# A graph-attention kernel: the centre part of the outputs moves from a VectorE add into the contraction

## The chip, the cores and the metric

The kernel runs on one core of one Trainium2 chip. The time is that of one launch on the device, in microseconds (us). Five engines run side by side: TensorE (PE; its weight loads are shown as PEld), VectorE (DVE), ScalarE (ACT), GpSimd (POOL) and SyncE (SP), which only issues DMAs. They are kept in order by semaphores.

## The reference

Eight images of 32 features x 512 points go through two layers of the same kind. For each point four orders of the points (two Morton, two Hilbert curves) each give a window of K = 10 neighbours. A row of the attention input holds, for each neighbour, the centre's features and the difference to the centre; attention over the 10 neighbours runs in heads of 32 columns, and a linear map and a convolution follow. Cut to what matters here:

```python
center = feats[:, :, None, :]
gf = concatenate([broadcast_to(center, (B, N, k, C)), neigh - center], axis=-1)   # 4 orders, stacked
qh = x16.reshape(B * N, k, nheads, headdim)
scores = einsum('bihd,bjhd->bhij', qh, qh) / sqrt(headdim)
attn = softmax(scores, axis=-1)
out = einsum('bhij,bjhd->bihd', attn, qh)          # attn sums to one: the centre columns pass through
fused = out @ W_lin.T + b_lin
h = einsum('oc,bnkc->bonk', W_conv, fused)
h = lrelu(instance_norm(h, (2, 3)))                # mean and variance over points and neighbours
feats1 = h.max(axis=-1)                            # maximum over the 10 neighbours
```

Layer 0 gives 32 outputs, layer 1 gives 64. A third convolution, an attention with sigmoid scores and a feed-forward block of width 512 follow.

## The kernel before

**Ranks.** Up to about 105 us the kernel computes the keys of the four orders and each point's rank, by comparing all keys with each other.

**Passes.** The main part has four passes: `PASSES` = (images 0 to 3, layer 0), (images 4 to 7, layer 0), then the same two for layer 1. A pass p works on BH = 4 images at once and has STEPS = 43 steps of G = 12 points, that is 120 rows (point, neighbour). Passes 0 to 3 start at 135, 244, 360 and 471 us. Each engine has its own `step`, and `behind(stage, p, t - lag, ...)` says how many steps behind the first stage a stage runs. The stages of one step are these:

- `form_x` (GpSimd, L647): the differences neighbour minus centre of the next step, fp16
- `scores` (TensorE, L1120 and L1128): mask, then 8 matmuls; `score_max` (VectorE, L1506); `shift` (TensorE, L1136) subtracts the maximum; `exponentials` (ScalarE, L859)
- `exp_sum` (VectorE, L1510), `exp_factor` (VectorE, L1517, a reciprocal), `normalise` (GpSimd, L665)
- `turn` (TensorE, L1148): transposes of the weights; `factors` (ScalarE, L867) copies them to SBUF as `atT`, 84 rows (4 heads x a span of 21 points)
- `products` (TensorE, L1160): value rows times weights into PSUM. The values of a step come from DRAM by `window_in` (SP, L531), four slots ahead
- `output_add` (VectorE, L1530): products plus the centre part `z`, spread over the 10 neighbours, to `ys` in SBUF; `output_stats` (L1538) and `output_max` (L1543) read `ys`

**The next pass is prepared beside this one.** `spare_work` puts part j of `prepare` behind step 7 + j, 33 parts in all. At parts 1 and 2 (4 and 5 for the second half of layer 1's outputs) TensorE makes the centre part (`centre`, L925 and L927), which ScalarE copies to `z` with the bias (L761). At steps 6 to 21 of passes 0 and 1 VectorE makes the one-hot tables (`one_hots`, L1398, four an instruction group) with which TensorE sorts the features (L916); these are the sorting steps, in which `exp_factor` goes last. Pass 2 sorts for pass 3 with tables read back from DRAM. ScalarE copies the sorted features out of PSUM; VectorE makes their low parts (L1410). From part 21 on TensorE makes the value rows in units of 128 positions (`unit`, L974); `unit_taken` (ScalarE, L752) copies a unit to a staging buffer and stores it to DRAM from ScalarE's queue. There are 5 units for layer 0, 10 for layer 1, and two staging buffers in turn, `fT` and `cen32`.

**SP's queue** works in its written order: at each step the value window of that step, and in steps 29 to 36 of passes 0 to 2 also two loads of a masked head (`heads_in`, L405), 16 in all. Below, steps 29 to 39 are called the loading stage.

## Time and profile before

| | us |
|---|---|
| median of 3 runs (639.55 to 645.85) | 645.09 |
| the profiled execution | 643.92 |
| its span | 642.1 |
| PE, busy in the span | 506.6 (79%) |
| DVE | 514.7 (80%) |
| ACT | 347.9 (54%) |
| POOL | 381.9 (59%) |
| mean granted TensorE clock | 0.912 |

The four passes take 108.6, 116.1, 111.0 and 120.9 us, first score maximum to first score maximum. No engine is full over the whole span; which one leads changes with the stretch. In a profile row, the idle time in brackets is that of the engine just before the row, and behind the arrow stands what ended it. Durations of neighbours on one engine overlap, so what an instruction takes of its engine is read from one start to the next.

### The profile page before, as it was taken

The page shows a single profiled execution, that of the slowest core. Times are in us where ns is not written, and L with a number is a line of the kernel's source. Part 1 is how long each engine was busy: PE and PEld are TensorE (multiplying, and loading weights), DVE is VectorE, ACT ScalarE, POOL GpSimd, SP SyncE. Part 2 cuts the span into 40 slices and gives each one's busy share as a digit, 9 for nine tenths or more (in the row PEclk, how much of TensorE's full clock was granted, in tenths as well). Part 3 has the DMA queues.
Part 4 walks back from the last instruction along what each step waited for, and adds up shares of the span by engine and source line. Part 5 has one row for each costly group of instructions (what it writes and reads, how often), then busy time and mean ns, then how long its engine had stood idle before and what let it go on. Part 6 is the DMA issues. An engine that isn't in the chain of part 4 may idle for free.

```text
span 642.1 us, 15852 instructions
## 1 busy us (share of the span) xinstructions
PE 506.6 (79%) x5255; PEld 317.7 (49%) x5260; DVE 514.7 (80%) x1721; ACT 347.9 (54%) x741; POOL 381.9 (59%) x453
## 2 busy tenths in 40 slices
PE   1867774658778978887897989999797888888967
PEld 1622331234344645444475555567564556555646
DVE  6886599949998668999765797897689789889851
ACT  7459894834665635444554465555444553644241
POOL 9330595155558768555776866786575977765000
PEclk9989996969999989899899889999886968978978
DMA  3101651133643540120045375716515411111000
GB/s 81 26 1 23 160 94 35 41 88 104 226 179 149 109 66 25 39 58 15 14 104 130 118 222 175 212 44 148 116 40 163 141 41 34 40 31 31 7 0 34
DMA packets 45353, 53.96 MB, mean 84 GB/s; under 512 B 8032, under 2 KB 34984, under 8 KB 45248
## 3 DMA queue, kind: packets, MB, share of 16 engines
q1 hardware_dynamic: 36108, 46.68, 27.0%
q10 hardware_dynamic: 8320, 6.19, 3.1%
q8 instruction: 42, 0.69, 0.5%
q0 software_dynamic: 848, 0.11, 0.2%
q14 instruction: 35, 0.29, 0.1%
HBM read 29.74 MB, written 15.56 MB: 71 GB/s over the span
## 4 chain that ended last, share of the span: by engine, by line
POOL 39%; issue 20%; DVE 14%; PE 10%; DMA 9%; SPq 4%; ACT 2%; POOLq 0%; ACTq 0%; DVEq 0%
POOL xq L647 20%; POOL at L665 16%; DMA value_scratch<-cen 5%; DVE arena L1377 4%; DVE arena L1398 2%; PE bank L1148 2%; SPq L405 2%; PE bank L1128 2%; DMA arena<-split_scratch 1%; PE bank L983 1%; PE bank L1160 1%; PE bank L1120 1%; PE bank L990 1%; POOL arena L682 1%; DMA chunk_scratch<-ys 1%
## 5 line engine op out<-in xcount | busy, mean ns | idle before, releaser
L665 POOL TENSOR_TENSOR at<-ex,rs 120x336 f32<-120x336 f32 x172 | 131.5, 765 | 142.6 <-DVE rs L1517 142.1
L647 POOL TENSOR_TENSOR xq<-arena 128x480 f16<-128x480 f32 x172 | 181.0, 1053 | 25.7 <-ACT arena L735 20.3
L859 ACT ACTIVATE ex<-bank 120x336 f32<-120x336 f32 x172 | 77.4, 450 | 179.2 <-PE bank L1136 88.4
L1506 DVE TENSOR_REDUCE mx<-bank 120x16 bf16<-120x336 f32 x172 | 84.9, 494 | 79.4 <-PE bank L1128 78.3
L1148 PE MATMUL bank<-ident,at 120*84 120x120 f32 x688 | 112.2, 290 | 36.5 <-POOL at L665 35.1
L1148 PEld LDWEIGHTS bank<-ident,at 120*84 120x84 f32 x688 | 74.6, 130 | 73.0 <-POOL at L665 66.3
L867 ACT COPY atT<-bank 84x480 f32<-84x480 f32 x172 | 95.1, 553 | 26.9 <-PE bank L1148 25.7
L1160 PE MATMUL bank<-atT,val 84*32 84x120 f32 (+1 forms) x1376 | 98.1, 297 | 6.6 <-ACT atT L867 3.4
L1128 PE MATMUL bank<-arena,xq 128*128 128x84 f16 x1376 | 92.3, 216 | 11.9 <-DMA arena<-arena 5.6
L1128 PEld LDWEIGHTS bank<-arena,xq 128*128 128x128 f16 x1376 | 79.3, 105 | 29.3 <-POOL xq L647 12.1
L1510 DVE TENSOR_REDUCE sm<-ex 120x16 f32<-120x336 f32 x172 | 84.7, 492 | 0.0
L1160 PEld LDWEIGHTS bank<-atT,val 84*32 84x32 f32 (+1 forms) x1376 | 53.3, 131 | 41.3 <-issue 35.4
L1120 PE MATMUL bank<-inner_mask,rows_ind 128*128 128x336 bf16 x168 | 57.8, 344 | 16.6 <-ACT ex L859 15.9
L836 ACT ACTIVATE bank<-bank 128x512 f32<-128x512 f32 x96 | 55.6, 579 | 9.6 <-PE bank L1079 9.6
L1079 PE MATMUL bank<-arena 128*128 (+1 forms) x187 | 47.3, 401 | 16.6 <-ACT bank L836 12.3
L1538 DVE BATCH_NORM_STATS2 bst<-ys 128x6 f32<-128x120 f32 (+1 forms) x258 | 59.0, 257 | 1.2
L1398 DVE TENSOR_SCALAR arena<-iota,ranks 128x512 f16<-128x512 f16 x192 | 59.3, 374 | 0.2 <-DVE ranks L1384 0.2
L1136 PE MATMUL bank<-mx,neg_ident 120*128 120x336 bf16 x172 | 58.4, 339 | 1.1 <-DVE mx L1506 1.1
L1530 DVE TENSOR_TENSOR ys<-bank,z 128x120 f32<-128x120 f32 (+1 forms) x172 | 57.3, 333 | 0.3 <-PE bank L1160 0.3
L1543 DVE TENSOR_REDUCE ymax<-ys 128x12 f32<-128x120 f32 (+1 forms) x172 | 55.5, 322 | 0.0
L916 PE MATMUL bank<-arena,fT 128*32 128x512 f16 x512 | 41.7, 402 | 12.6 <-DVE arena L1398 12.5
L622 POOL TENSOR_SCALAR arena<-arena,own 128x512 f32<-128x512 f32 x32 | 33.0, 1047 | 29.1 <-DMA arena<-split_scratch 29.1
(200 smaller groups left out, 660.1 us busy)
## 6 DMA issues: line engine op xcount, KB each, us to landing
perm_scratch<-arena SPq DMA_DIRECT2D x16, 512.0 KB, 3.3
arena<-perm_scratch SPq DMA_DIRECT2D x16, 512.0 KB, 7.9
val<-value_scratch SPq DMA_DIRECT2D x86, 84.0 KB
arena<-split_scratch SPq DMA_DIRECT2D x8, 512.0 KB, 5.5
val<-value_scratch SPq DMA_DIRECT2D x86, 42.0 KB
arena<-arena SPq DMA_DIRECT2D x48, 66.0 KB
value_scratch<-fT ACTq DMA_DIRECT2D x11, 256.0 KB, 4.7
value_scratch<-cen ACTq DMA_DIRECT2D x11, 256.0 KB, 5.1
```

The costliest lines, as they stand in the source:

```text
L647: ins = g.tensor_tensor(out, src, cen, ALU.subtract)
L665: g.tensor_tensor(by_head(at[0:ROWS, k, :]), by_head(ex[0:ROWS, k, :]), spread(heads(rs[0:ROWS, k, :]), SPAN), ALU.mult).then_inc(S["a_rea ...
L859: nc.scalar.activation(ex[0:ROWS, k, :], bank[k][0:ROWS, 0:BH * COLS], ACT.Exp, scale=HEAD_SCALE)\
L867: nc.scalar.copy(atT[:, k, :], bank[2 + k][0:COLS, 0:BH * ROWS]).then_inc(S["aT_sb"], 1)
L1120: nc.tensor.matmul(sc, rows_ind[:, :], msk, start=True, stop=False, skip_group_check=True)
L1128: ins = nc.tensor.matmul(sc[:, COLS * b:COLS * b + COLS], xq[:, k, ROWS * b:ROWS * b + 128], keys[par][:, b, a, :, G * t:G * t + SPAN], st ...
L1148: ins = nc.tensor.transpose(bank[2 + k][0:COLS, ROWS * b:ROWS * b + ROWS], at[0:ROWS, k, COLS * b:COLS * b + COLS], ident[0:ROWS, 0:ROWS])
L1160: ins = nc.tensor.matmul(bank[Y_BANK[k]][r:r + O, c:c + ROWS], val[:, s % SLOTS, O * b:O * b + O], atT[:, k, ROWS * b:ROWS * b + ROWS], st ...
L1398: ins = v.tensor_scalar(perm[:, n % 8, m, :], iota[:, :], ranks[:, r:r + 1], None, ALU.is_equal)
L1506: v.tensor_reduce(heads(mx[0:ROWS, k, :]), score_columns(k), AX.X, ALU.max).then_inc(S["mx_done"], 1)
L1510: v.tensor_reduce(heads(sm[0:ROWS, k, :]), by_head(ex[0:ROWS, k, :]), AX.X, ALU.add).then_inc(S["sum_done"], 1)
L1538: v.bn_stats(bst[:, g, bass.ds(t, 1), :], ys[:, k, ROWS * g:ROWS * g + real])
```

## The change

Three things are changed together.

1. The centre part becomes rows of the contraction. `value_dram` gets a fifth block beside the four heads, which holds the transposed centre part with its bias; a value window carries 105 rows instead of 84, and 21 constant rows of `atT` (`c_points`) pick the point. `output_add`, `ys` and `z` go. Statistics and maximum read the bank of the products, and the products of a step wait for `ymax_done` of two steps before, where they waited for `ys_done`. `centre` has features and weights exchanged, so that its result is transposed, and gets a matmul for the bias ahead of it. ScalarE copies the result to `zT` and stores it.
2. Four staging buffers for the value rows instead of two.
3. The low part of the sorted features is PSUM minus high part, in two instructions, where it was SBUF minus high part in one. The sort of image b + 2 waits for the low part of image b.

```diff
@@ constants, tensors
+        "c_points": np.tile(np.pad(ind, ((0, SPAN - G), (0, 0))), (1, BH)).astype(np.float32),
+        "c_zero": np.zeros((16, BH * max(OUTS)), np.float32),
-        value_dram = [nc.dram_tensor(f"value_scratch{q}", (HEADS, SW, BH * OUTS[PASSES[q][1]]), F32, kind="Internal").ap()
+        value_dram = [nc.dram_tensor(f"value_scratch{q}", (HEADS + 1, SW, BH * OUTS[PASSES[q][1]]), F32, kind="Internal").ap()
-        bias = [sb(f"bias{l}", [128, 1], F32) for l in range(2)]
+        bias = [sb(f"bias{l}", [1, 128], F32) for l in range(2)]
+        ones = sb("ones", [1, 128], F32)
-        z = sb("z", [128, 2, 2, NPAD], F32)
+        zT = sb("zT", [128, 2, 512], F32)
-        atT = sb("atT", [COLS, 2, BH * ROWS], F32)
+        atT = sb("atT", [COLS + SPAN, 2, BH * ROWS], F32)
-        val = sb("val", [COLS, SLOTS, BH * 64], F32)
-        ys = sb("ys", [128, 2, 2 * ROWS], F32)
+        val = sb("val", [COLS + SPAN, SLOTS, BH * 64], F32)
+        stage = sb("stage", [128, 2, 512], F32)
-            return vst[v if v < UNITS[0] else v % 2]
+            return vst[v] if v < UNITS[0] else (vst[0], vst[1], stage[:, 0, :], stage[:, 1, :])[v % 4]
@@ window_in
+                if t == 0:
+                    if p == 0:
+                        sp.wait_ge(S["z_pad"], 16 * len(PASSES))
+                    for g in range(PASSES[p][1] + 1):
+                        sp.wait_ge(S[f"z_out{g}"], 16 * z_rounds(p + 1, g))
@@ gpsimd, at the start
-            g.memset(z[:, :, :, N:NPAD], 0.0).then_inc(S["zeroed"], 1)
+            for k in range(2):
+                pool.dma_start(atT[COLS:COLS + SPAN, k, :], d["c_points"]).then_inc(S["masks"], 16)
+            for q in range(len(PASSES)):
+                w = BH * OUTS[PASSES[q][1]]
+                pool.dma_start(value_dram[q][HEADS, N:N + 16, :], d["c_zero"][:, 0:w]).then_inc(S["z_pad"], 16)
...
+                if k == 0:
+                    g.memset(s_hl[:, :, 1, 0:LEFT], 0.0)
+                    g.memset(s_hl[:, :, 1, LEFT + N + 4:SW], 0.0)
@@ scalar, unit_taken and z_out
-                        act.wait_ge(S[f"unit_out{v % 2}"], stored(v))
+                        act.wait_ge(S[f"unit_out{v % 4}"], stored(v))
...
-                    past(act, q, "ys_done")
-                    nc.scalar.activation(z[:, par, g, 0:N], bank[7][:, :], ACT.Identity, bias=bias[l][:, 0:1])\
-                        .then_inc(S["z_ready"], 1)
+                    if z_rounds(q, g):
+                        act.wait_ge(S[f"z_out{g}"], 16 * z_rounds(q, g))
+                    nc.scalar.copy(zT[:, g, :], bank[7][:, :]).then_inc(S["z_ready"], 1)
+                    act.wait_ge(S["z_ready"], Z_BEFORE[q] + g + 1)
+                    tiles = NT // (l + 1)
+                    rows = value_dram[q][HEADS, 128 * tiles * g:128 * tiles * (g + 1), :]
+                    nc.scalar.dma_start(rows.rearrange("(a p) c -> p a c", p=128),
+                                        zT[:, g, :].rearrange("p (a c) -> p a c", a=tiles)).then_inc(S[f"z_out{g}"], 16)
@@ tensor
+                        pe.wait_ge(S["sorted_low"], BH * q + b - 1)
...
                 def centre(g, part):
-                    w = slice(128 * g, 128 * g + 128)
+
+                    tiles, w = NT // (l + 1), BH * OUTS[l]
                     if part == 0:
-                        nc.tensor.matmul(bank[7][:, :], wcen[l][:, w], cen32[:, :], start=True, stop=False)
-                    else:
-                        nc.tensor.matmul(bank[7][:, :], wdif[l][:, w], F, start=False, stop=True).then_inc(S["z_psum"], 1)
+                        nc.tensor.matmul(bank[7][:, :], ones[:, :], window(bias[l][:, :], 0, [[0, 4], [1, 128]]),
+                                         start=True, stop=False, skip_group_check=True)
+                    for i in range(tiles):
+                        n = slice(128 * (tiles * g + i), 128 * (tiles * g + i) + 128)
+                        f, weights = ((cen32[:, n], wcen[l]), (F[:, n], wdif[l]))[part]
+                        ins = nc.tensor.matmul(bank[7][:, w * i:w * i + w], f, weights[:, :], start=False, stop=part == 1,
+                                               skip_group_check=True)
+                    if part == 1:
+                        ins.then_inc(S["z_psum"], 1)
...
-                freed(pe, s, "ys_done")
+                freed(pe, s, "ymax_done")
@@ vector
-                        v.tensor_tensor(s_hl[:, b, 1, :], Sx[par][:, b, :], s_hl[:, b, 0, :], ALU.subtract)\
+                        psum, end = bank[SORT_BANK[b % 2]], LEFT + N
+                        v.tensor_tensor(s_hl[:, b, 1, LEFT:end], psum[:, :], s_hl[:, b, 0, LEFT:end], ALU.subtract)
+                        v.tensor_tensor(s_hl[:, b, 1, end:end + 4], window(psum[:, :], N - 1, [[0, 4]]),
+                                        s_hl[:, b, 0, end:end + 4], ALU.subtract)\
                             .then_inc(S["sorted_low"], 1)
...
-            def output_add(p, t, k):
...
             def output_stats(p, t, k):
-                dve.wait_ge(S["ys_done"], STEPS * p + t + 1)
+                dve.wait_ge(S["y_psum"], STEPS * p + t + 1)
...
-                    v.bn_stats(bst[:, g, bass.ds(t, 1), :], ys[:, k, ROWS * g:ROWS * g + real])
+                    v.bn_stats(bst[:, g, bass.ds(t, 1), :], bank[Y_BANK[k]][:, ROWS * g:ROWS * g + real])
...
-                v.tensor_reduce(ymax_of(p)[:, :, bass.ds(G * t, G)], by_point(ys[:, k, 0:ROWS * (l + 1)], l),
+                v.tensor_reduce(ymax_of(p)[:, :, bass.ds(G * t, G)], by_point(bank[Y_BANK[k]][:, 0:ROWS * (l + 1)], l),
```

VectorE in a sorting step with a low part, before: maximum over scores, add, statistics, maximum over neighbours, exponent sum, low part, one-hot tables, reciprocal.

```order
L1506 TENSOR_REDUCE mx<-bank 120x16 [waits shifted,sc_ready]
L1530 TENSOR_TENSOR ys<-bank,z 128x120 [waits ymax_done,y_psum]
L1538 BN_STATS bst<-ys 128x6 [waits ys_done]
L1543 TENSOR_REDUCE ymax<-ys 128x12
L1510 TENSOR_REDUCE sm<-ex 120x16 [waits e_ready]
L1410 TENSOR_TENSOR arena<-arena 128x528 [waits sorted_sb]
L1398 TENSOR_SCALAR arena<-iota,ranks 128x512 [waits perm_out5,sorted_psum]
L1398 TENSOR_SCALAR arena<-iota,ranks 128x512 x3
L1517 RECIPROCAL rs<-sm 120x16 [waits a_ready,sum_done]
```

The same step in the changed kernel (its lines have other numbers).

```order
L1541 TENSOR_REDUCE mx<-bank 120x16 [waits shifted,sc_ready]
L1561 BN_STATS bst<-bank 128x6 [waits y_psum]
L1566 TENSOR_REDUCE ymax<-bank 128x12
L1545 TENSOR_REDUCE sm<-ex 120x16 [waits e_ready]
L1443 TENSOR_TENSOR arena<-bank,arena 128x512 [waits sorted_sb]
L1444 TENSOR_TENSOR arena<-bank,arena 128x4
L1430 TENSOR_SCALAR arena<-iota,ranks 128x512 [waits perm_out5,sorted_psum]
L1430 TENSOR_SCALAR arena<-iota,ranks 128x512 x3
L1552 RECIPROCAL rs<-sm 120x16 [waits a_ready,sum_done]
```

The add is gone and the statistics wait for the products alone; in the other steps, not shown, the reciprocal now stands directly behind the exponent sum.

TensorE at the first centre matmul of pass 2's preparation (for layer 1), before.

```order
L1148 MATMUL bank<-ident,at 84x120 x3
L1160 MATMUL bank<-atT,val 64x120 [waits ys_done,value_in2,aT_sb]
L1160 MATMUL bank<-atT,val 64x120 x3
L925 MATMUL bank<-cen,wcen 128x512 [waits cen_done]
L1120 MATMUL bank<-inner_mask,rows_ind 128x336 [waits e_ready]
```

And in the changed kernel.

```order
L1179 MATMUL bank<-ident,at 84x120 x3
L1191 MATMUL bank<-atT,val 64x120 [waits ymax_done,value_in2,aT_sb]
L1191 MATMUL bank<-atT,val 64x120 x3
L950 MATMUL bank<-bias,ones 128x512 [waits cen_done]
L955 MATMUL bank<-wcen,cen 128x256 x2
L1151 MATMUL bank<-inner_mask,rows_ind 128x336 [waits e_ready]
```

A matmul of 512 columns for the bias stands ahead, one of 512 columns is now two of 256 (four of 128 in layer 0), and the products wait for `ymax_done`.

## Rows read from the trace of the kernel before

**Rows 1.** Busy time of each engine by stretch: stretch, length, PE, PEld, DVE, ACT, POOL

```profile
255.80:305.40 49.60, 39.47 (x458) 21.16 (x452) 48.97 (x167) 23.12 (x46) 27.61 (x32) 0.97 0.14 38
378.80:428.80 50.00, 48.81 (x581) 29.12 (x580) 43.61 (x145) 26.66 (x56) 36.47 (x41) 1.00 0.54 156
470.90:591.90 121.00, 101.56 (x966) 68.94 (x963) 105.15 (x329) 61.10 (x115) 87.96 (x93) 0.83 0.22 67
```

**Rows 2.** Timeline of VectorE, a sorting step of pass 1: start, duration, instruction

```profile
290.18 0.44 DVE L1506 TENSOR_REDUCE mx<-bank 120x16 bf16<-120x336 f32 x1
290.54 0.26 DVE L1530 TENSOR_TENSOR ys<-bank,z 128x120 f32<-128x120 f32 x1
290.83 0.29 DVE L1538 BATCH_NORM_STATS2 bst<-ys 128x6 f32<-128x120 f32 x1
...
293.10 0.44 DVE L1506 TENSOR_REDUCE mx<-bank 120x16 bf16<-120x336 f32 x1
```

**Rows 3.** Timeline of three engines, plain steps of pass 3 (layer 1)

```profile
546.17 0.50 DVE L1506 TENSOR_REDUCE mx<-bank 120x16 bf16<-120x336 f32 x1
...
546.58 0.49 DVE L1510 TENSOR_REDUCE sm<-ex 120x16 f32<-120x336 f32 x1
546.99 0.40 DVE L1530 TENSOR_TENSOR ys<-bank,z 128x240 f32<-128x240 f32 x1
...
547.30 0.24 DVE L1517 RECIPROCAL rs<-sm 120x16 f32<-120x16 f32 x1
...
547.62 0.75 POOL L665 TENSOR_TENSOR at<-ex,rs 120x336 f32<-120x336 f32 x1 [0.21 <-DVE rs L1517]
...
547.81 0.38 DVE L1543 TENSOR_REDUCE ymax<-ys 128x24 f32<-128x240 f32 x1
...
548.34 1.03 POOL L647 TENSOR_TENSOR xq<-arena 128x480 f16<-128x480 f32 x1
548.43 0.61 PE L1148 MATMUL bank<-ident,at 120*84 120x120 f32 x4
...
548.97 0.63 PE L1160 MATMUL bank<-atT,val 84*64 84x120 f32 x8
...
550.24 0.51 DVE L1506 TENSOR_REDUCE mx<-bank 120x16 bf16<-120x336 f32 x1
```

**Rows 4.** Timeline of TensorE at centre matmuls, passes 0 and 1, and VectorE behind

```profile
153.28 0.51 PE L1128 MATMUL bank<-arena,xq 128*128 128x84 f16 x8
...
154.19 0.44 DVE L1506 TENSOR_REDUCE mx<-bank 120x16 bf16<-120x336 f32 x1
...
271.97 1.13 PE L925 MATMUL bank<-cen,wcen 128*128 128x512 f32 x2
273.03 0.62 PE L916 MATMUL bank<-arena,fT 128*32 128x512 f16 x8
```

**Rows 5.** Timeline at low parts: of the transposed and of the sorted features

```profile
155.64 0.68 DVE L1318 TENSOR_TENSOR fT<-bank,fT 128x512 f16<-128x512 f32 x1
...
418.83 0.83 DVE L1410 TENSOR_TENSOR arena<-arena 128x528 f16<-128x528 f32 x1
...
419.05 1.49 POOL L647 TENSOR_TENSOR xq<-arena 128x480 f16<-128x480 f32 x1
```

**Rows 6.** Timeline of SP's queue and TensorE, loading stage of pass 1

```profile
324.90 1.49 SPq L405 DMA_DIRECT2D arena<-arena  x2
...
327.10 3.11 SPq L405 DMA_DIRECT2D arena<-arena  x2
...
350.78 2.42 SPq L531 DMA_DIRECT2D val<-value_scratch  x3
...
351.03 0.63 PE L1160 MATMUL bank<-atT,val 84*32 84x120 f32 x8 [2.48 <-issue]
```

**Rows 7.** Waits: engine line <- what it waited for: us in total, times, longest

```profile
ACT cen L752 <- DMA value_scratch<-cen: 14.5, 9, 2.0
PE bank L1079 <- DVE fT L1318: 3.6, 1, 3.6
```

42 lines of the change are left out of this document (17 added, 25 removed), and 2 rows, old and new, of the table S.

## The prediction

> **What bounds the kernel now.** I read the table of stretches first, because the four passes are limited by different things. Pass 1 while its features are sorted, 255.8 to 305.4 us: VectorE is busy 48.97 of 49.60 us, the others are not. Pass 2 in the same phase takes its one-hot tables from DRAM, and there TensorE leads: 48.81 of 50.00 us. Pass 3 as a whole has no full engine: VectorE 105.15 of 121.00 us, GpSimd 87.96 [rows 1]. So a VectorE instruction that goes is worth its full time in the sorting steps of passes 0 and 1 and less elsewhere.
>
> Second, the timeline of VectorE in one sorting step. Score maximum to score maximum is 2.92 us without a gap. What an instruction occupies is the distance to the next start, not its duration: the add begins at 290.54, the statistics at 290.83, so it holds VectorE for 0.29 us, of which the wait for its own result is a part: the next start lies 0.03 after its end [rows 2].
>
> Third, a plain step of layer 1 on three engines. Here no engine is full; a ring goes round once in two steps: maximum (546.17), exponent sum (546.58), add (546.99), reciprocal (547.30), normalise on GpSimd (547.62), transposes (548.43), products (548.97), the next scores, and the maximum at 550.24. That is 4.07 us, 2.03 us a step [rows 3].
>
> **The change, edit by edit.** The sum is made against the profiled execution's own 643.9 us (span 642.1); the median of the runs shown is 645.1, so it is 1.2 us below it.
>
> *The add goes, sorting steps.* There are 16 in each of passes 0 and 1. The statistics now read PSUM behind the maximum and wait for products that are a step old. 0.29 us each [rows 2]. Four of the 32 are decided by TensorE (next edit): 28 x 0.29 = **-8.1**.
>
> *The bias matmul.* Each group of the centre part gets a matmul of 512 fp32 columns ahead of it. The nearest row is the centre matmul itself: two passes from 271.97 to 273.03, 1.06 us [rows 4]. Cutting the rest into 128 or 256 columns keeps the number of columns, so I take nothing for it. Six such matmuls: one before the sort, where TensorE waits 3.6 us for VectorE right behind it [rows 7], costs nothing. Pass 0: scores end at 153.79, the maximum starts at 154.19, so 0.4 is covered and 0.65 shows [rows 4]. Pass 1 has two, with little slack, 1.0 each. Pass 2 has two where TensorE is the full engine: 2.1. Together **+4.7**; between 0 (all covered) and 5 x 1.06 = 5.3.
>
> *The add goes, other steps.* The reciprocal now stands right behind the sum and must wait for it: 0.49 + 0.03 = 0.52 instead of the 0.41 between their neighbours' starts, 0.11 lost. Layer 1: the add held 0.31 [rows 3], so 0.20 is won once in a ring of two steps, 0.10 a step. Layer 0: some 0.19 less 0.11, 0.04 a step; 25 such steps give **-0.9**. Pass 3: 43 steps and 5 of drain; 0.10 where the ring leads, 0.20 where VectorE does, 0 where GpSimd's extra work does. I take 0.10, nearest to the plain steps: **-5.0** (0 to -9.6). Pass 2 in its sorting phase: TensorE is idle only 1.2 of 50 us [rows 1], so **-1.2** and no more.
>
> *The new wait.* Products now wait for the maximum over neighbours of two steps before, instead of the add. At 548.97 the products start; that maximum ended at 548.19 [rows 3]. It must lose 0.78 us first. In a plain step it cannot: the transposes ahead of the products wait for a normalise whose reciprocal stands just ahead of it on VectorE. In a sorting step it stands before the one-hot tables. Nothing. The sort's new wait for the low part of two images before lies three steps back on VectorE: nothing.
>
> *Low parts from PSUM.* One subtraction of 0.83 us becomes one of the form of the transposed features' low part, 0.68 us, and one of 4 elements [rows 5]; 16 of each. The 0.15 saved and the small instruction (0.06 to 0.24) cancel. But beside the old one at 418.83 GpSimd's difference takes 1.49 us, where it takes 1.03 in other steps [rows 3, 5]. Two of the four in each pass fall in plain steps; in passes 0 and 1 that is four times up to 0.46. I take **-0.6**, between +1 and -2. The Trainium skill (SBUF — State Buffer, Who interferes with whom) says that a tensor_tensor with both inputs in SBUF contends with GpSimd's reads for a shared port pair, and one input is now in PSUM. By that rule the trace agrees with 1.49 against 1.03, and all of the 4 x 0.46 would come back.
>
> *Four staging buffers.* They take away ScalarE's waits for its own stores: 14.5 us in 9 waits [rows 7]. These lie in the loading stage, steps 29 to 39 of a pass. There the SP queue is full: in pass 1 it issues 16 head loads and 8 value windows back to back from 324.90 to 350.78, each window behind two head loads, which take up to 3.1 us for two [rows 6]. TensorE's products at 351.03 had waited 2.48 us with ScalarE's part long done, and the window that they read was issued in that queue. So TensorE would reach that point earlier and wait there longer: I cost the buffers at **0**, and what hides them is the queue. If that cover were gone, pass 1 and 2 could give some 3 us each. Windows now carry 105 rows for 84. In that stage two head loads (8 partitions x 4 images x 2 parts each) and one window are 212 packets a step, to be 233. If only the window's share slows by a quarter, that is a quarter of some 0.6 us in 8 steps, 1.3 us a pass; the queue may also not feel it. **+1.0** for three passes, between 0 and +8 (10% of 26 us in each).
>
> *Others.* Six more DMAs and two memsets on GpSimd stand before its waits of the start; the store of the centre part costs ScalarE an issue in steps that it does not lead; the first windows wait for it, and it was issued before the ranks were counted. Nothing, at most +0.5.
>
> Sum: -8.1 + 4.7 - 0.9 - 5.0 - 1.2 - 0.6 + 1.0 = -10.1; 643.9 - 10.1 = **633.8, said as 634 us**, 1.7% under the median.
>
> **The rivals.**
>
> 1. *The loading stage falls behind (slower).* Place: head loads and value windows at steps 29 to 36 of passes 0 to 2. For it: the queue is already without a gap and products already wait for its windows [rows 6]. Price: 10% more packets, 2.6 us a pass, and up to four stores of 256 KB in flight beside them instead of two. If each step of that stage goes from 3.2 us (25.9 / 8) to 4.2, it is 8 us a pass, 24 in all, less the 10 of the forecast with its 1.0 put back: 643.9 - 11.1 + 24 = 657; half of that effect 645. It turns the sign from 11.1 / 3 = 3.7 us a pass on. Against it: ScalarE hands over one unit a step in any case, and what is sent earlier is out of the way later. For over 651: 0.08.
>
> 2. *Reads of PSUM cost VectorE more.* Statistics and maximum now read PSUM, two instructions in layer 0, three in layer 1. The maximum over scores, a PSUM read of 336, takes 0.44 in one row and 0.50 in another [rows 2, 3]. If each moved read cost that 0.06 more, sorting steps lose 32 x 0.12 = 3.8, pass 3 up to 43 x 0.18 = 7.7: with two thirds of these 642. Against it: the exponent sum, the same size from SBUF, takes 0.49, not less [rows 3]. The Trainium skill (VectorE: DVE Perf Modes, The TRN2 errata) has 120 fixed cycles for PSUM to SBUF and 58 for SBUF to SBUF; by it each moved read would cost 65 ns more. By that rule 0.44 should be longer than 0.49, and the trace does not agree. Chance 0.10.
>
> 3. *The saving drowns in the ring.* Pass 3 gives 1, the sorting steps become led by TensorE's sort (39.47 us busy in 16 steps, 2.5 a step, against 2.62 to be reached [rows 1]), the bias costs all 5.3: 641. Chance 0.17.
>
> 4. *The buffers pay, and the bias is hidden.* The loading stage gets 2 to 3 us shorter in passes 1 and 2, TensorE covers half of the bias: 634 - 5 - 2.4 = 626 or so. For it: ScalarE's 14.5 us [rows 7]. Chance 0.13.
>
> 5. *The new wait holds the products.* If they lost the 0.78 us, it would be some 0.3 in half of the plain steps, 12 us: 646. Chance 0.05.
>
> Forecast as worked out: 0.47, its own range 628 to 639.
>
> **The numbers.** Runs of this kernel lie within 6 us, so about 1% is what a measurement can tell from no change; faster by over 1% means under 638.6. Most of the forecast (0.44) and rival 4 (0.13) and a part of rivals 2 and 3 (0.06) lie there: 0.63. Within 1%: 0.27. Slower: 0.10, rival 1 and a tail of 2 and 5. The range that leaves out 2 in 10 is 623 to 644.
>
> **What would show it.** Sorting steps of passes 0 and 1: maximum to maximum 2.62 us instead of 2.92, VectorE still full. The steps at 8 and 9 of pass 0 and 8, 9, 11 and 12 of pass 1 and 2: a bias matmul of 1.06 us, and VectorE idle behind it. Plain steps of layer 1: 1.93 instead of 2.03. Waits of ScalarE for its stores gone, the gap of TensorE before the products at steps 33 to 39 longer, and the loading stage as long as before. Products should not wait for the maximum over neighbours. I am wrong if the loading stage changes by over 3 us in a pass, if statistics or maximum from PSUM hold VectorE over 0.1 us longer than they did, or if pass 3 changes by under 1 or over 9 us.

## The result: 1.4% faster, as forecast, with one term of the sum worth nothing and another too small

| | before | changed |
|---|---|---|
| median, us | 642.57 (4 runs, 639.55 to 645.85) | 635.34 (4 runs, 631.75 to 636.89) |
| the profiled execution, us | 643.92 | 636.79 |
| its span, us | 642.1 | 635.0 |
| mean granted TensorE clock | 0.912 | 0.933 |

The ratio is 0.986, 95% interval 0.981 to 0.991. The forecast was 634. The passes, from first score maximum to first score maximum (the last to the end of its last maximum), went from 108.6, 116.1, 111.0, 120.9 us to 112.4, 116.5, 107.7, 115.2: the first got 3.8 us **slower**, though half of the forecast's largest term lay in it, the second stood still, the last two won 3.2 and 5.7. The stretch behind the last pass won 2.6.

From the page of the changed kernel, all four engines, and the one-hot tables (line, engine, operation, count, busy us, mean ns of one):

```profile
PE 500.4 (79%) x5307; PEld 319.5 (50%) x5312; DVE 484.8 (76%) x1566; ACT 346.9 (55%) x741; POOL 380.9 (60%) x460
L1430 DVE TENSOR_SCALAR arena<-iota,ranks 128x512 f16<-128x512 f16 x192 | 65.0, 406 | 0.0
```

VectorE has 30 us less to do (514.7 before). But a one-hot table, which the change does not touch, takes 406 ns in the mean, for 374 before on the same page (59.3 us for 192).

The table of stretches of the changed kernel: the 16 sorting steps of pass 1, pass 2 while it sorts, pass 3 (columns as in [rows 1]; the third number from the end is the granted clock):

```profile
259.40:311.70 52.30, 44.77 (x472) 24.95 (x472) 46.85 (x154) 23.10 (x46) 27.71 (x32) 0.90 0.17 49
382.60:428.00 45.40, 45.21 (x536) 28.15 (x534) 34.16 (x114) 22.43 (x48) 30.77 (x36) 1.00 0.62 188
472.10:587.30 115.20, 94.73 (x965) 65.24 (x964) 95.59 (x288) 60.92 (x115) 88.48 (x94) 0.90 0.26 78
```

The sorting steps of pass 1 take 52.3 us, 2.7 more than before, and VectorE is no longer full in them (it was, 48.97 of 49.60 [rows 1]). Pass 2 is TensorE's as before.

**The sorting step.** Timeline of VectorE and GpSimd in the changed kernel, the step that answers to [rows 2]:

```profile
296.82 0.24 DVE L1552 RECIPROCAL rs<-sm 120x16 f32<-120x16 f32 x1
296.98 0.44 DVE L1541 TENSOR_REDUCE mx<-bank 120x16 bf16<-120x336 f32 x1
...
297.14 0.75 POOL L683 TENSOR_TENSOR at<-ex,rs 120x336 f32<-120x336 f32 x1 [1.18 <-DVE rs L1552]
297.34 0.27 DVE L1561 BATCH_NORM_STATS2 bst<-bank 128x6 f32<-128x120 f32 x1
297.53 0.26 DVE L1566 TENSOR_REDUCE ymax<-bank 128x12 f32<-128x120 f32 x1
297.71 0.49 DVE L1545 TENSOR_REDUCE sm<-ex 120x16 f32<-120x336 f32 x1
297.85 1.03 POOL L665 TENSOR_TENSOR xq<-arena 128x480 f16<-128x480 f32 x1
...
298.12 1.69 DVE L1430 TENSOR_SCALAR arena<-iota,ranks 128x512 f16<-128x512 f16 x4
...
299.74 0.24 DVE L1552 RECIPROCAL rs<-sm 120x16 f32<-120x16 f32 x1
299.90 0.44 DVE L1541 TENSOR_REDUCE mx<-bank 120x16 bf16<-120x336 f32 x1
```

In the kernel before, in the step of [rows 2]:

```profile
291.05 1.03 POOL L647 TENSOR_TENSOR xq<-arena 128x480 f16<-128x480 f32 x1
...
291.21 0.49 DVE L1510 TENSOR_REDUCE sm<-ex 120x16 f32<-120x336 f32 x1
291.62 1.39 DVE L1398 TENSOR_SCALAR arena<-iota,ranks 128x512 f16<-128x512 f16 x4
```

Maximum to maximum is 2.92 us, as before. The exponent sum starts 0.73 behind the maximum, where it started 1.03 behind it. So the 0.3 of the add are really won there, and the four one-hot tables take 1.69 where they took 1.39: they give exactly that back. One by one (shortest, median and longest in ns), before:

```profile
L1398 DVE TENSOR_SCALAR arena<-iota,ranks x4: 340/340/602, 291.6 to 292.7; 128x512 f16<-128x512 f16 x4
```

and changed:

```profile
L1430 DVE TENSOR_SCALAR arena<-iota,ranks x4: 341/342/904, 298.1 to 299.5; 128x512 f16<-128x512 f16 x4
```

Three tables take 0.34 in both kernels. The first takes 0.60 before and 0.90 now, and ends at 299.03, 0.15 behind the end of GpSimd's difference (297.85 + 1.03 = 298.88); before, it ended at 292.22, 0.14 behind that end at 292.08. This reads as a wait for GpSimd inside the table's own duration, in the old kernel too. The experiments below test it.

**The bias.** TensorE and VectorE at step 8 of pass 0, changed (before: [rows 4]):

```profile
151.16 1.51 PE L950 MATMUL bank<-bias,ones 1*128 1x512 f32 x2 [0.46 <-ACT cen L795]
152.60 2.08 PE L955 MATMUL bank<-wcen,cen 128*128 128x128 f32 x8
154.47 1.01 PE L1179 MATMUL bank<-ident,at 120*84 120x120 f32 x4
...
156.35 0.51 DVE L1541 TENSOR_REDUCE mx<-bank 120x16 bf16<-120x336 f32 x1 [2.67 <-PE bank L1159]
```

The bias pair took 1.51 us, the centre tiles behind it 2.08 where the centre matmul took 1.12 before, the transposes 1.01 for 0.57, and VectorE sat idle 2.67 us. Step 8 took 5.66 us for 2.91. The table of stretches shows what went with it (same columns):

```profile
150.00:151.00 1.00, 0.71 (x15) 0.27 (x11) 1.00 (x5) 0.97 (x2) 0.15 (x1) 1.00 0.01 2
151.00:152.00 1.00, 0.84 (x2) 0.29 (x2) 1.00 (x5) 0.41 (x2) 1.00 (x2) 0.88 0.00 0
152.00:153.00 1.00, 1.00 (x3) 0.40 (x3) 1.00 (x3) 0.14 (x1) 0.58 (x1) 0.50 0.24 69
```

The granted clock is 1.00 up to the bias matmul, 0.88 in the microsecond in which it starts and 0.50 behind it: from 2.4 to 1.2 GHz. It is 0.50 up to 158. In pass 1 the order is another: there the clock fell at 264.4, 2.5 us ahead of the first bias matmul (266.90), and stayed at 1.2 GHz for 10.2 us; step 8 of that pass took 6.49 us for 2.96.

### The profile page after: what moved, and what is told of

Same layout as the page of the kernel before. It is cut to its first block, busy times and chain, and to the rows that moved or that the text cites. A ratio compares the mean times of both kernels' runs of the same rounds, so it can differ in the third digit from the quotient of the medians.

```text
span 635.0 us, 15652 instructions
## 1 busy us (share of the span) xinstructions
PE 500.4 (79%) x5307; PEld 319.5 (50%) x5312; DVE 484.8 (76%) x1566; ACT 346.9 (55%) x741; POOL 380.9 (60%) x460
## 4 chain that ended last, share of the span: by engine, by line
POOL 35%; issue 20%; PE 19%; DVE 16%; SPq 4%; DMA 3%; ACT 2%; POOLq 0%; DVEq 0%; ACTq 0%
POOL xq L665 18%; POOL at L683 14%; DVE arena L1409 4%; PE bank L1179 3%; PE bank L1191 3%; DVE arena L1430 3%; PE bank L1159 2%; PE bank L1005 2%; SPq L411 2%; PE bank L1151 1%; DMA arena<-split_scratch 1%; PE bank L1014 1%; PE bank L1021 1%; ACT atT L890 1%; PE bank L1167 1%
## 5 line engine op out<-in xcount | busy, mean ns | idle before, releaser
L665 POOL TENSOR_TENSOR xq<-arena 128x480 f16<-128x480 f32 x172 | 177.8, 1034 | 26.3 <-ACT arena L753 20.4
L1179 PE MATMUL bank<-ident,at 120*84 120x120 f32 x688 | 108.9, 284 | 29.4 <-POOL at L683 28.9
L890 ACT COPY atT<-bank 84x480 f32<-84x480 f32 x172 | 95.3, 554 | 34.8 <-PE bank L1179 34.1
L1191 PE MATMUL bank<-atT,val 105*32 105x120 f32 (+1 forms) x1376 | 95.2, 292 | 20.0 <-ACT atT L890 13.1
L1159 PE MATMUL bank<-arena,xq 128*128 128x84 f16 x1376 | 89.8, 212 | 11.9 <-DMA arena<-arena 5.6
L1191 PEld LDWEIGHTS bank<-atT,val 105*32 105x32 f32 (+1 forms) x1376 | 51.5, 127 | 54.3 <-issue 34.7
L1430 DVE TENSOR_SCALAR arena<-iota,ranks 128x512 f16<-128x512 f16 x192 | 65.0, 406 | 0.0
L1110 PE MATMUL bank<-arena 128*128 (+1 forms) x187 | 45.2, 387 | 15.8 <-ACT bank L859 13.4
L1561 DVE BATCH_NORM_STATS2 bst<-bank 128x6 f32<-128x120 f32 (+1 forms) x258 | 56.3, 246 | 0.7 <-PE bank L1191 0.5
L1566 DVE TENSOR_REDUCE ymax<-bank 128x12 f32<-128x120 f32 (+1 forms) x172 | 56.1, 326 | 0.0
L1552 DVE RECIPROCAL rs<-sm 120x16 f32<-120x16 f32 x172 | 43.2, 251 | 4.8
```

Source lines behind the costliest of these rows:

```text
L665: ins = g.tensor_tensor(out, src, cen, ALU.subtract)
L890: nc.scalar.copy(atT[0:COLS, k, :], bank[2 + k][0:COLS, 0:BH * ROWS]).then_inc(S["aT_sb"], 1)
L1159: ins = nc.tensor.matmul(sc[:, COLS * b:COLS * b + COLS], xq[:, k, ROWS * b:ROWS * b + 128], keys[par][:, b, a, :, G * t:G * t + SPAN], st ...
L1179: ins = nc.tensor.transpose(bank[2 + k][0:COLS, ROWS * b:ROWS * b + ROWS], at[0:ROWS, k, COLS * b:COLS * b + COLS], ident[0:ROWS, 0:ROWS])
L1191: ins = nc.tensor.matmul(bank[Y_BANK[k]][r:r + O, c:c + ROWS], val[:, s % SLOTS, O * b:O * b + O], atT[:, k, ROWS * b:ROWS * b + ROWS], st ...
L1430: ins = v.tensor_scalar(perm[:, n % 8, m, :], iota[:, :], ranks[:, r:r + 1], None, ALU.is_equal)
```

## The experiments

There are two theories on the sorting step. **P** (port): GpSimd's two instructions of a step, 0.75 + 1.03 = 1.78 us, and VectorE's one-hot tables, 4 instructions in 1.13 us, exclude each other; 2.91 is their sum. **V**: VectorE's own work is the bound, as the prediction had it, and the tables got slower for some other reason. All intervals are those of 95% for the ratio to the kernel before. The experiments are set against 0.986 (0.981 to 0.991) of the changed kernel, which ran only 4 times and in another session, so differences to it below some 0.5% are not settled by the times, but by the steps of the profiles. For e1 to e3 there is a second yardstick: e4 below, the changed kernel with two staging buffers, ran in their session and has 0.991 (0.988 to 0.994). If those buffers are worth nothing, as e10 says, the changed kernel belongs nearer to the slow end of its interval.

### Taking work off GpSimd (e2)

```diff
+                nb = BH // 2 if t > 0 and sorting(p, t - 1) else BH
-                src = window(sx[:, 0, :], G * t, [[SW, BH], [1, G], [1, K]])
+                src = window(sx[:, 0, :], G * t, [[SW, nb], [1, G], [1, K]])
```

> The changed kernel in which GpSimd's difference covers two of four images in the steps that are formed during sorting (32 instructions of 240 elements instead of 480); the other two keep old values, so scores are not the reference's. Nothing is taken off VectorE. Theory P (GpSimd's two instructions and VectorE's one-hot tables exclude each other, 1.78 + 1.13 = 2.91 us): maximum to maximum falls by what the difference gets shorter, from 2.91 to 2.4 to 2.5, where VectorE's own 2.43 stops it; first one-hot 0.34 to 0.45 us instead of 0.90; kernel 13 to 15 us faster than the changed one (about 621). Rival V (VectorE alone is the bound, its one-hots got slower for another reason, such as reads of PSUM beside them): 2.91 stays, kernel unchanged at 635.

Measured: ratio 0.981 (0.977 to 0.985). Maximum to maximum 2.49 us in the plain sorting steps of both passes. Timeline of VectorE and of GpSimd's difference:

```profile
288.87 0.44 DVE L1542 TENSOR_REDUCE mx<-bank 120x16 bf16<-120x336 f32 x1
...
289.74 0.60 POOL L666 TENSOR_TENSOR xq<-arena 128x240 f16<-128x240 f32 x1
290.02 1.26 DVE L1431 TENSOR_SCALAR arena<-iota,ranks 128x512 f16<-128x512 f16 x4
...
291.36 0.44 DVE L1542 TENSOR_REDUCE mx<-bank 120x16 bf16<-120x336 f32 x1
```

The four tables one by one (shortest, median, longest in ns):

```profile
L1431 DVE TENSOR_SCALAR arena<-iota,ranks x4: 340/342/475, 290.0 to 290.9; 128x512 f16<-128x512 f16 x4
```

VectorE's instructions are the same as in the changed kernel, and its step is 0.42 shorter, by the 0.43 that GpSimd's difference lost (1.03 to 0.60). V falls. The 32 sorting steps together took 94.5 us for 102.5 in the changed kernel, 8.0 less: the plain ones are 0.42 shorter each, but steps 15 and 19 of pass 0, with a low part, took 3.94 us for 3.52, which nothing here explains. The 13 to 15 us expected of the total did not come: it shows some 3 (0.981 against 0.986), or 6 to 7 against e4's 0.991. Passes 2 and 3, which this edit does not touch, took 109.5 and 116.0 us here, for 107.7 and 115.2.

### Giving VectorE the add back, in the sorting steps only (e3)

```diff
+            def spare_add(p, t, k):
+                dve.wait_ge(S["y_psum"], STEPS * p + t + 1)
+                v.tensor_tensor(spare[:, k, :], bank[Y_BANK[k]][:, 0:ROWS], spare[:, k, :], ALU.add)
...
+                if late:
+                    behind(spare_add, p, t - 5, 1 - k)
                 behind(output_stats, p, t - 5, 1 - k)
```

> The changed kernel with an add that nothing needs (products plus a spare buffer, 128x120, 0.26 us) put back before the statistics, in the 32 sorting steps only. Theory P: it fits into the time in which the first one-hot table waits for GpSimd, maximum to maximum stays 2.91 to 2.92, kernel unchanged within 1 us (635). Rival V: 0.19 to 0.29 a step, 6 to 9 us slower (641 to 644).

Measured: 636.0 us, ratio 0.991 (0.988 to 0.995). V's 6 to 9 us more would be 0.995 to 1.000 from the changed kernel's 0.986, at the edge of the interval, and 1.000 to 1.005 from e4's 0.991, outside it. The step decides:

```profile
290.88 0.44 DVE L1543 TENSOR_REDUCE mx<-bank 120x16 bf16<-120x336 f32 x1
291.25 0.26 DVE L1561 TENSOR_TENSOR spare<-bank,spare 128x120 f32<-128x120 f32 x1
291.43 0.27 DVE L1567 BATCH_NORM_STATS2 bst<-bank 128x6 f32<-128x120 f32 x1
```

Plain sorting steps stay at 2.91 to 2.92 us with one instruction more. The add held VectorE for 0.18 here, where the statistics do not wait for it; the other 0.11 of the 0.29 [rows 2] had been the wait for its result.

### The same cut in GpSimd's work, in the kernel before (e9)

> The kernel before, with GpSimd's difference covering two of four images in the steps formed during sorting, as in e2; nothing is taken off VectorE, and the scores of the other two images are made from old values. Theory P: the first one-hot table of each step took 0.60 us before, where the others take 0.34, because it waited for GpSimd; with a difference that ends 0.43 us earlier it does not, so maximum to maximum falls by some 0.26, from 2.92 to 2.66, and the kernel by 28 x 0.26 = 7 us, to about 635. Rival V (VectorE was full with its own work, as the prediction read it): 2.92 and 642.

Measured: 636.7 us, ratio 0.990 (0.986 to 0.993), maximum to maximum 2.66 us:

```profile
287.91 0.45 DVE L1507 TENSOR_REDUCE mx<-bank 120x16 bf16<-120x336 f32 x1
...
289.37 1.13 DVE L1399 TENSOR_SCALAR arena<-iota,ranks 128x512 f16<-128x512 f16 x4
...
290.57 0.45 DVE L1507 TENSOR_REDUCE mx<-bank 120x16 bf16<-120x336 f32 x1
```

The four tables one by one:

```profile
L1399 DVE TENSOR_SCALAR arena<-iota,ranks x4: 347/350/350, 289.4 to 290.1; 128x512 f16<-128x512 f16 x4
```

The tables take 1.13 for 1.39, all four alike. Over all 192 tables of a kernel, the longest took 605 ns before, 915 in the changed kernel and 394 in e9. So VectorE was "full" for 48.97 of 49.60 us [rows 1] with 0.26 us a step of waiting inside one instruction. In this kernel 2.66 is VectorE's own work; in the changed one P gives 2.91 and in e2 0.75 + 0.60 + 1.13 = 2.48, where 2.92 and 2.49 were measured. That the sum comes so near has a share of chance in it. The tables never overlap GpSimd's first instruction, which waits for the reciprocal behind them; only the difference and the first table meet, and the ring between the engines, worked out further down, has other links.

The Trainium skill (SBUF — State Buffer, Who interferes with whom) calls this an exclusive lock: a tensor_scalar of VectorE that uses both ports and an instruction of GpSimd share a port pair, whoever issues first holds it for its whole instruction, and the other fully blocks. By that rule, the trace agrees: the first table of the changed kernel starts to be counted at 298.12, with GpSimd's difference under way since 297.85, and ends 0.15 behind GpSimd's end, and its neighbours take 0.34. That it ends 0.15 and not 0.34 behind says that not quite the whole instruction is held back, or that GpSimd's recorded end is late. I had read this section, and used it for the tensor_tensor alone.

### A version that uses it (e6)

```diff
+                nb = BH - 1 if t > 0 and sorting(p, t - 1) else BH
...
+            def last_image(p, t, k):
+                b = BH - 1
+                v.tensor_tensor(xq[:, k, ROWS * b:ROWS * BH].rearrange("p (n i) -> p n i", n=G),
+                                window(Sx[p % 2][:, b, :], G * t, [[1, G], [1, K]]),
+                                window(Frep[p % 2][:, b, :], G * t, [[1, G], [0, K]]), ALU.subtract).then_inc(S["x_dve"], 1)
```

> The changed kernel; in the 32 steps formed while features are sorted, GpSimd forms the differences of three images and VectorE those of the fourth (128x120), between statistics and exponent sum. Theory P (GpSimd's instructions and the one-hot tables exclude each other): GpSimd 0.71 + 0.79, one-hots 1.13, so 2.63; VectorE 2.43 + 0.2 = 2.63: maximum to maximum 2.63 to 2.70 instead of 2.91, 6 to 9 us less, about 627. Rival V (VectorE's own work is the bound): 2.91 + 0.2, 6 us slower, 641.

Measured: 635.1 us, ratio 0.989 (0.985 to 0.993): no gain to be seen over the changed kernel. Maximum to maximum went from 2.91 to 2.75, half of what was expected: three images take GpSimd 0.86 us, not 0.79, and 0.75 + 0.86 + 1.13 = 2.74 is what P gives with that. Rival V, which had 6 us more, is out again. The 32 sorting steps took 101.3 us, 1.1 less than in the changed kernel: the plain ones won 0.17 each, the four with a low part lost part of it again (3.26 us for 3.02 in pass 1), and step 6 of each pass took 0.6 more. Passes 2 and 3, untouched, took 109.1 and 118.3 us for 107.7 and 115.2.

### The bias (e1, e5, e7)

e1 leaves out the bias matmul; a bias that is the same for every point and neighbour of a channel is subtracted again with the mean.

```diff
-                    if part == 0:
-                        nc.tensor.matmul(bank[7][:, :], ones[:, :], window(bias[l][:, :], 0, [[0, 4], [1, 128]]),
-                                         start=True, stop=False, skip_group_check=True)
...
-                        ins = nc.tensor.matmul(bank[7][:, w * i:w * i + w], f, weights[:, :], start=False, stop=part == 1,
+                        ins = nc.tensor.matmul(bank[7][:, w * i:w * i + w], f, weights[:, :], start=part == 0, stop=part == 1,
```

> The changed kernel without the six bias matmuls; the first centre matmul of each tile starts the accumulation. The bias is the same for all points and neighbours of a channel, and the normalisation that follows subtracts the mean, so it is only left out of numbers that cancel it. Theory A (the bias matmul and the clock fall behind it make the long steps 8): step 8 of passes 0 and 1 falls from 5.66 and 6.49 us to 3.5 to 4.5, the granted clock stays at full speed there, the kernel is 4 to 8 us faster than the changed one (about 629). Theory B (cutting the centre matmul into four tiles of 128 columns makes them): steps 8 stay above 5, the kernel gains 1 to 2 us.

Measured: 628.6 us, ratio 0.979 (0.975 to 0.982). Step 8 of passes 0 and 1 took 2.92 and 2.96 us. That is theory A; theory B is out by one row, the four tiles of 128 columns, two passes each, at full clock:

```profile
151.90 1.16 PE L952 MATMUL bank<-wcen,cen 128*128 128x128 f32 x8 [0.45 <-ACT cen L795]
```

against 1.13 for one of 512 columns [rows 4]. More than the bias is gone here, against what the expectation says: in this form the flag that starts an accumulation stands at every tile, and the centre's first product is lost in all tiles but the last. e5 has the flag at the first matmul of the bank alone (`start=part == 0 and i == 0`), and is the changed kernel without the bias, complete.

> Like e1_no_bias, but only the first of the centre matmuls of a bank carries the flag that starts an accumulation. In e1 every tile carried it, and each such flag made the bank forget what the other tiles had summed, so that the centre's first product was lost in all tiles but the last. Now nothing but the cancelled bias is left out. Same instructions, so the time of e1 is expected: 628 to 629, steps 8 of passes 0 and 1 at 2.9 to 3.0 us, granted clock 1.00 around them.

Measured: **626.3 us** (624.9 to 629.9, 6 runs), ratio 0.977 (0.973 to 0.981), the fastest of all, 5.8 us (0.9%) under the changed kernel by the ratios, with intervals that only just do not overlap, and it computes all that the changed kernel does but the bias that cancels. In the session of e1 and e4 the bias is worth 0.979 against 0.991, 7.8 us. The Trainium skill (PSUM — Partial Sum Buffer, The four PSUM rules) says what the flag does in a bank with several tiles: it clears the marks of the whole bank, so that the next matmul onto another tile overwrites instead of adding. e1 and e5 fit it: with the same instructions but for the flag, the outputs differ and the time does not.

e7 keeps the bias matmul, but over 128 contraction rows, 127 of them zero:

```diff
-        bias = [sb(f"bias{l}", [1, 128], F32) for l in range(2)]
-        ones = sb("ones", [1, 128], F32)
+        bias = [sb(f"bias{l}", [128, 128], F32) for l in range(2)]
+        ones = sb("ones", [128, 128], F32)
...
+            link(v.memset(ones[:, :], 0.0))
+            v.memset(ones[0:1, :], 1.0)
```

> The changed kernel with the bias matmul's contraction over 128 rows, of which 127 are zero, instead of over one row; columns and count stay. Theory C (a matmul that uses one row of the array makes the chip take the clock back): granted clock 1.00 in the steps 8 and 9 of passes 0 and 1, the bias matmul pair 1.06 to 1.12 instead of 1.51 us, step 8 at 3.9 to 4.2 instead of 5.66 and 6.49, kernel 3 to 5 us faster than the changed one (about 631). Rival T (it is the 1.06 us of streaming and the displaced schedule, whatever the rows): steps 8 and clock as in the changed kernel, 635.

Measured: 632.3 us, ratio 0.984 (0.980 to 0.989), which the times alone do not separate from the changed kernel. The profile does, TensorE at step 8 of pass 0:

```profile
149.83 1.13 PE L950 MATMUL bank<-bias,ones 128*128 128x512 f32 x2 [0.45 <-ACT cen L795]
```

That is 1.13 for 1.51. At one clock the number of rows makes no difference: in the changed kernel's pass 1 the bias pair over one row took 2.07 us with the clock at 0.50 and 1.12 with it at 1.00:

```profile
266.90 2.07 PE L950 MATMUL bank<-bias,ones 1*128 1x512 f32 x2
...
278.69 1.12 PE L950 MATMUL bank<-bias,ones 1*128 1x512 f32 x2
```

The difference is the clock. Of the 3 to 5 us that theory C expected of the total, the ratios show 1.2. The table of stretches of e7:

```profile
150.00:160.00 10.00, 8.89 (x103) 6.02 (x104) 9.56 (x31) 4.20 (x9) 5.84 (x8) 1.00 0.48 162
266.00:276.00 10.00, 9.32 (x96) 5.57 (x94) 9.43 (x30) 3.50 (x8) 5.21 (x6) 1.00 0.29 83
```

One profile could be luck, so I counted in all 14 profiles of this study how long the clock was at 1.2 GHz in steps 8 to 12, where the centre part is made:

| profiles | pass 0 | pass 1 | pass 2 |
|---|---|---|---|
| bias over one row (changed, e2, e3, e4, e6, e11, e12) | in 5 of 7: 3.4 to 6.8 us | in 6 of 7: 3.4 to 8.7 us | in 2 of 7: 3.4 us |
| bias over 128 rows, as a ScalarE operand or left out (before, e1, e5, e7, e8, e9, e10) | in none of 7 | in 2 of 7 (e8, e9): 3.4, 4.3 us | in none of 7 |

In passes 0 and 1 that is 11 of 14 stretches against 2 of 14: a strong tendency, and no rule without exception, since e12 has the one-row matmul and kept its clock. In pass 0 each fall began behind the start of the bias matmul, by 0.6 to 1.8 us, and there the one-row matmul can be its cause. In pass 1 most falls came too early for that. Six kernels of either sort (before, e1, e7, e8, e10, e12) fell for 3.4 us from some point between 257 and 260, and e9 for 6.8. Four with the one-row matmul (changed, e4, e6, e11) fell between 258 and 265, 2.5 to 5.9 us ahead of their bias matmul, and stayed down for 10 to 14 us. What began these falls was not found, and that the one-row matmul made them longer is not shown. Counted by falls: steps 8 to 12 of passes 0 to 2 hold five matmuls of this place in every profile. Within 2 us behind the start of one, the clock fell in 9 of 35 cases with the one-row matmul (five in pass 0, e2 and e3 at the second of pass 1, e3 and e11 in pass 2), and in none of 35 without it.

At full clock the bias matmul costs what the prediction said. e7 against e5, steps 8 to 12: pass 0 0.57 us (said 0.65), pass 1 2.01 (2.0), pass 2 1.71 (2.1), 4.3 in all for 4.7, and the ratios say 4.6 (0.984 against 0.977, same session). In the changed kernel's profile the same steps took 9.7 us more than in e5, 53.7 for 44.0.

### Both together (e8)

> e5 and e6 together: no bias matmul, and VectorE forms the differences of one image in the sorting steps. If the two gains are independent, 635.3 - 6.7 - 7.5 = 621 (619 to 624). If the clock takes a part back because TensorE comes closer to full in the sorting steps (2.5 us busy of 2.65), or the loading stage does, 624 to 628.

Measured: 628.5 us, ratio 0.979 (0.976 to 0.983): not faster than e5 (0.977), and above both expected ranges. Plain sorting steps took 2.75 us for 2.92, but the 32 sorting steps together 95.8 us for 95.3 in e5: step 6 of each pass took 0.5 to 0.6 more, the four steps with a low part 0.2 more, and step 8 of pass 1, which fell into 3.4 us of half clock, 4.21 for 2.92. Passes 0 and 1 together took 218.8 us for 219.5. Pass 3, whose code is that of e5, took 118.7 us for 115.2. Seven profiles with this pass 3 and sorting steps of 2.91 (changed, e1, e3, e4, e5, e7, e11) have 114.4 to 116.7 us there; the three with shorter sorting steps 116.0 (e2), 118.3 (e6) and 118.7 (e8). The half-clock time in pass 3 was 30.7 us in those three, but also in e1, e3, e4 and e7. Why pass 3 was longer in e6 and e8 stays open. What the plain sorting steps save is thus lost in two places, in the other sorting steps and in pass 3.

### The staging buffers, alone and undone (e10, e4)

e10 gives the kernel before four buffers; e4 gives the changed kernel two again, by the same lines the other way. The edit of e10, cut to its main line:

```diff
-            return vst[v if v < UNITS[0] else v % 2]
+            return vst[v] if v < UNITS[0] else (vst[0], vst[1], stage[:, 0, :], stage[:, 1, :])[v % 4]
```

> The kernel before with four staging buffers for the value rows, nothing else. Rival S (the buffers pay): steps 29 to 39 of passes 1 and 2 each 2 us shorter, 638. As predicted (the SP queue hides it): 0 to 1 us, 641 to 642; ScalarE's waits for its stores gone.

> The changed kernel with two staging buffers for the value rows in turn, as before. Theory S (the buffers pay): ScalarE waits some 14 us for its stores again, steps 29 to 39 of passes 1 and 2 take 2 us more each, kernel 3 to 5 us slower than the changed one (about 639). Rival Q (as predicted, the SP queue hides it): steps 29 to 39 as in the changed kernel, kernel unchanged (635).

Measured: the kernel before with four buffers, 641.9 us, ratio 0.999 (0.996 to 1.003); the changed kernel with two, 636.7, ratio 0.991 (0.988 to 0.994). In e4 ScalarE's waits are back:

```profile
ACT cen L770 <- DMA value_scratch<-cen: 10.9, 7, 2.5
ACT fT L770 <- DMA value_scratch<-fT: 4.5, 4, 1.6
```

and in e10 and the changed kernel there is no such row. Before, these waits were 16.9 us (14.5 [rows 7] and 2.4 for `fT`); without them e10 is 0.1% faster, and both ends of the interval lie within 0.4%. Between e4 and the changed kernel the intervals overlap (0.991 and 0.986). The loading stage (steps 29 to 39) of passes 1 and 2 took 29.4 and 31.5 us before, 28.8 and 32.1 in e4, 27.5 and 29.5 in the changed kernel, but 28.8 and 31.5 in e1 with the same four buffers: the single profiles differ by more than the buffers do. What ends the products' wait is the value window, as forecast. Products at steps 31 and 32 of pass 1 in the changed kernel:

```profile
343.77 0.41 PE L1191 MATMUL bank<-atT,val 105*32 105x120 f32 x8 [0.70 <-ACT atT L890]
347.45 0.41 PE L1191 MATMUL bank<-atT,val 105*32 105x120 f32 x8 [1.47 <-ACT atT L890]
```

The arrow names ScalarE, yet the windows of these two steps landed at 343.68 and 347.36, 0.09 before each start; the first had been issued at 336.91, behind head loads in SP's queue.

### The low parts (e11)

```diff
-                        v.tensor_tensor(s_hl[:, b, 1, LEFT:end], psum[:, :], s_hl[:, b, 0, LEFT:end], ALU.subtract)
...
+                        v.tensor_tensor(s_hl[:, b, 1, :], Sx[par][:, b, :], s_hl[:, b, 0, :], ALU.subtract)\
```

> The changed kernel with the low parts of the sorted features again as one subtraction from SBUF, 528 columns. As predicted, PSUM as an input was worth 0.6 us: 636, and GpSimd's difference beside it takes up to 1.49 us instead of 1.03. In the sorting steps of passes 0 and 1 it matters only by whether the subtraction is excluded by GpSimd too: then steps 15 and 19 grow from 3.0 or 3.5 to 3.2 or 3.6 us as before.

Measured: 639.1 us, ratio 0.992 (0.988 to 0.996). Step 19 of pass 1 in e11, behind the exponent sum, and the difference of GpSimd beside it:

```profile
301.32 1.02 POOL L665 TENSOR_TENSOR xq<-arena 128x480 f16<-128x480 f32 x1
...
301.59 1.32 DVE L1442 TENSOR_TENSOR arena<-arena 128x528 f16<-128x528 f32 x1
302.83 1.13 DVE L1430 TENSOR_SCALAR arena<-iota,ranks 128x512 f16<-128x512 f16 x4
```

The same step in the changed kernel:

```profile
303.68 1.03 POOL L665 TENSOR_TENSOR xq<-arena 128x480 f16<-128x480 f32 x1
...
303.95 0.68 DVE L1443 TENSOR_TENSOR arena<-bank,arena 128x512 f16<-128x512 f32 x1
...
304.62 1.13 DVE L1430 TENSOR_SCALAR arena<-iota,ranks 128x512 f16<-128x512 f16 x4
```

From SBUF the subtraction waits for GpSimd (1.32 for 0.83 [rows 5]) and then the tables follow: 3.59 us a step. From PSUM it runs beside GpSimd, in the time in which the tables would have waited, and the tables start 0.09 before GpSimd ends (304.71) and take their 1.13: 3.02 us. 0.58 is won in each of steps 15 and 19 of pass 1, and only 0.1 in pass 0 (3.52 for 3.60). So in pass 1 the low part costs a sorting step 0.1 us where it had cost 0.68.

### The add in the plain steps (e12)

```diff
                 if not late:
+                    behind(spare_add, p, t - 5, 1 - k)
                     behind(exp_factor, p, t - 2, k)
```

> The changed kernel with an add that nothing needs (products plus a spare buffer, 128x120 or 128x240) put back between exponent sum and reciprocal in all steps but the 32 sorting ones. By the prediction's terms this part of the edit gave 0.9 + 1.2 + 5.0 us, so 635.3 + 7.1 = 642; plain steps of pass 3 at 2.03 instead of 1.93. Rival (most of pass 3's gain is the clock or other work): 637 to 639.

Measured: 643.4 us, ratio 1.001 (0.999 to 1.004). Maxima in plain steps of pass 3, changed:

```profile
544.78 0.50 DVE L1541 TENSOR_REDUCE mx<-bank 120x16 bf16<-120x336 f32 x1
...
548.66 0.51 DVE L1541 TENSOR_REDUCE mx<-bank 120x16 bf16<-120x336 f32 x1
```

and in e12:

```profile
544.01 0.51 DVE L1543 TENSOR_REDUCE mx<-bank 120x16 bf16<-120x336 f32 x1 [0.27 <-PE bank L1160]
...
548.06 0.51 DVE L1543 TENSOR_REDUCE mx<-bank 120x16 bf16<-120x336 f32 x1
```

Two steps take 3.88 us against 4.05, 1.94 against 2.03 a step. With the add back in the plain steps, the whole gain of the change is gone: 0.986 to 1.001 is 10 us, and against e3, which has it back in the sorting steps only, or e4, still 0.010 or 6 us. The prediction had 7.1.

## Why the prediction was right in its total, and where it was wrong

The total is right, but in part by luck: two terms missed by 13 us together in the profile, and stretches that no experiment explains gave it back.

**Right: the plain steps of layer 1.** 1.93 was forecast, 1.94 measured; pass 3 was to win 5.0 and won 5.7 in the profile. Single profiles of the same pass 3 differ by 2 us, so a match within 1 us is luck; e12 puts all plain steps together at 6 to 10 us, for 7.1. Two of the products behind these terms are a little off (25 x 0.04 is 1.0, not 0.9, and 48 x 0.10 is 4.8, not 5.0), and the slips cancel.

**Wrong: "the add goes, sorting steps", -8.1.** It was 0: steps stay at 2.91 to 2.92 where 2.62 was forecast (e3: an add put back costs the step nothing). The failed step is the reading of [rows 1, 2] that VectorE busy 48.97 of 49.60 us makes an instruction of it worth its full time. Part of the busy time was a wait for GpSimd inside the first one-hot table, 0.26 us a step by e9. The bound in the changed kernel is a ring: reciprocal, normalise, difference, one-hot tables, reciprocal. Reciprocal to normalise 0.32 (296.82 to 297.14), normalise to difference 0.71 (297.14 to 297.85), the difference 1.03, and 0.86 from its end (298.88) to the next reciprocal (299.74), 2.92. The row that would have told it, the longest of four tables at 602 ns, lay under a grouped row of 1.39 us for four. No rival had this case. Rival 3 came nearest in its words (the saving drowns in a ring) and had another ring.

**Too small: the bias matmul, +4.7.** At full clock it is 4.3 (e7 against e5), so its terms 0.65, 2 x 1.0 and 2.1 were good. In the profile of the changed kernel the steps around it lose 9.7 against e5, and the rest goes with the clock, which was at 1.2 GHz for 15.3 us of these steps and in e5 for none: e12, which has the one-row matmul and no half clock there, took 49.2 us for 53.7. The step that failed is to price a matmul of one row from a row at full clock with 128 rows [rows 4] and to take the clock as given. In pass 0 the clock fell behind the one-row matmul; in pass 1 it fell ahead of it, so only a part of the loss is its doing. On the total the bias is 5.8 us (changed against e5) or 7.8 (e4 against e1), where the range had ended at 5.3, and 4.6 over 128 rows; the intervals of the one-row and the 128-row form overlap (0.986 and 0.984), so the total does not show by itself what the one row costs.

**Low parts, -0.6.** Sign right, reason half right. In the profiles steps 15 and 19 won 1.2 us in pass 1 and 0.2 in pass 0; the mechanism was that one input from PSUM no longer waits for GpSimd, while the prediction had counted what GpSimd gets back. The time, 0.992 for 0.986 with overlapping intervals, does not size it better.

**Four staging buffers, 0.** Right, by e10 (-0.1%, interval -0.4 to +0.3). The queue hides them as said: windows land 0.09 us ahead of the products. "+1.0 for bigger windows" is not seen: the loading stage is no longer with 105 rows than with 84 (29.5 and 27.5 us against 31.5 and 29.4, and 28.8 and 32.1 with two buffers). Rival 1 is out.

**Reads of PSUM (rival 2).** Out: the statistics take 0.27 us from PSUM, 0.29 from SBUF [rows 2], the maximum over neighbours 0.26 in both. **The new wait (rival 5).** Out: the products wait for it once in 172 steps, 0.8 us in step 6 of pass 1; the plain sorting steps kept their length.

Counted over the profiles: plain sorting steps 0 for -8.1, bias +9.4 in steps 8 to 12 of passes 0 to 2 (53.7 for 44.3) for +4.7, pass 3 and the end behind it -8.3 for -5.0, loading stages -4.1 for +1.0, the rest -4. The first two misses go against the change by 13 us. That the total still came out at 635.3 for 634 is because the loading stages, pass 3 and the rest gave as much the other way. In pass 3 the clock was at 1.2 GHz for 23.9 us, for 41.0 before; but e1, e4 and e7, with 30.7 us there, differ from the changed kernel by 0.9 us at most, so the clock is not shown as the cause for pass 3. How the -4.1 and the -4 come about was not tried.
